# Eight operand blocks of an expert layer, moved to other places in the partition

**Profile.** How to read it: one execution, slowest core, us unless ns; L and a number is a source line. 1 busy time by engine, 2 the same in 40 slices (tenths; PEclk the granted TensorE clock), 3 DMA queues, 4 the chain that set the end, 5 groups by cost and what they waited for, 6 DMA issues and landing times.

```text
span 201.9 us, 3388 instructions
## 1 busy us (share of the span) xinstructions
PE 196.8 (98%) x1217; PEld 161.9 (80%) x1217; DVE 135.4 (67%) x311; ACT 91.5 (45%) x189; POOL 5.1 (3%) x16
## 2 busy tenths in 40 slices
PE   8999999999999999999999999999999999999993
PEld 7846746646555769897999999999999999999993
DVE  0675553347448897976967787878778687876543
ACT  2341535305305576575643635455463645544240
POOL 7200000000000000000000000000000000000000
PEclk9999999999999999999999999999999999999999
DMA  6999999999999999400889594592799600000003
GB/s 228 388 412 411 404 402 400 406 407 403 406 412 412 406 415 419 176 2 0 29 176 191 124 227 19 202 147 11 283 73 28 22 5 0 0 0 0 3 0 91
DMA packets 11312, 41.09 MB, mean 204 GB/s; under 512 B 1376, under 2 KB 2592, under 8 KB 11296
## 3 DMA queue, kind: packets, MB, share of 16 engines
q1 hardware_dynamic: 11168, 40.76, 65.7%
q10 hardware_dynamic: 128, 0.11, 0.2%
HBM read 39.03 MB, written 0.46 MB: 196 GB/s over the span
## 4 chain that ended last, share of the span: by engine, by line
PE 93%; DMA 2%; ACT 1%; DVE 1%; issue 1%; DVEq 0%
PE scores L961 30%; PE ptb L997 18%; PE ob L1067 10%; PE scores L1095 10%; PE ob L961 8%; PE ptb L864 2%; DMA front<-xw 2%; PE mb L1055 2%; PE scores L864 1%; PE tail L1116 1%; PE ob L1078 1%; PE ptb L925 1%; ACT probs L481 1%; PE ptb L891 1%; DVE rows L857 1%; PE ob L915 1%
## 5 line engine op out<-in xcount | busy, mean ns | idle before, releaser
L509 ACT CAST hhi<-rows 128x448 fp32r<-128x448 f32 (+1 forms) x33 | 18.2, 555 | 51.0 <-DVE rows L795 46.7
L801 DVE TENSOR_TENSOR hlo<-rows,hhi 128x448 fp32r<-128x448 f32 (+1 forms) x33 | 20.1, 611 | 19.0 <-ACT hhi L509 18.7
L961 PE MATMUL scores<-x2hi,whi 128*128 128x448 f32 (+1 forms) x116 | 30.4, 343 | 0.2 <-issue 0.2
L961 PE MATMUL scores<-x2lo,whi 128*128 128x448 f32 (+1 forms) x116 | 29.9, 338 | 0.0
L961 PE MATMUL scores<-x2hi,wlo 128*128 128x448 f32 (+1 forms) x116 | 29.7, 337 | 0.0
L680 DVE TENSOR_TENSOR wlo<-ring,whi 128x768 fp32r<-128x768 f32 x28 | 26.8, 957 | 2.6
L429 ACT CAST whi<-ring 128x768 fp32r<-128x768 f32 x28 | 23.3, 831 | 0.0
L997 PE MATMUL ptb<-hhi,wlo 128*128 128x448 f32 (+1 forms) x68 | 23.3, 342 | 0.0
L997 PE MATMUL ptb<-hlo,whi 128*128 128x448 f32 (+1 forms) x68 | 23.2, 341 | 0.0
L997 PE MATMUL ptb<-hhi,whi 128*128 128x448 f32 (+1 forms) x68 | 23.2, 341 | 0.0
L961 PEld LDWEIGHTS scores<-x2hi,whi 128*128 128x128 f32 x116 | 20.4, 188 | 2.2 <-issue 0.6
(11 more groups left out here) (219 smaller groups left out, 265.8 us busy)
## 6 DMA issues: line engine op xcount, KB each, us to landing
rows<-ctx_n SPq DMA_DIRECT2D x24, 512.0 KB, 11.7
ring<-ctx_t SPq DMA_DIRECT2D x24, 500.0 KB, 7.6
ring<-wffn SPq DMA_DIRECT2D x14, 768.0 KB, 9.3
rows<-w32T SPq DMA_DIRECT2D x6, 224.0 KB, 11.4
front<-xw SPq DMA_DIRECT2D x1, 768.0 KB, 4.5
first<-wffn SPq DMA_DIRECT2D x1, 768.0 KB, 14.5
first<-wffn SPq DMA_DIRECT2D x2, 384.0 KB, 15.6
wkv<-wproj SPq DMA_DIRECT2D x1, 512.0 KB, 9.9
```

Source lines behind the costliest of these rows:

```text
L509: act.copy(hhi[b % 2][:, t], hid[b % 2][:, t]).then_inc(hhi_done, 1)
L801: dve.tensor_tensor(hlo[b % 2][:, t], hid[b % 2][:, t], hhi[b % 2][:, t].bitcast(F32), ALU.subtract).then_inc(hlo_done, 1)
L961: ins = mm(dst, w[k], xx[:, k, t], start=n == 0, stop=n == 3 * KD - 1)
```

**Starting point.**

| | before |
|---|---|
| median of 3 runs | 203.87 us (203.54 to 204.26) |
| profiled execution, its own time | 203.69 us |
| profiled execution, span | 201.9 us |
| TensorE products busy | 196.8 us (98%), 1217 instructions |
| weight loads busy | 161.9 us (80%) |
| VectorE busy | 135.4 us (67%) |
| ScalarE busy | 91.5 us (45%) |
| granted TensorE clock | 1.0 in the profiled execution |
| chain that ended last | TensorE 93%, DMA 2%, others below |
| its largest lines | L961 scores 30%, L997 ptb 18%, L1067 ob 10%, L1095 scores 10%, L961 ob 8% |

**Computes.**

```python
x = x + attention(layernorm(x), ctx, ...)
h = layernorm(x)
probs = softmax(h @ router_w.T); w = top_p_weights(probs, 0.9)
for e in range(8):
    g = silu(h @ gate_w[e].T)
    u = h @ up_w[e].T
    out = out + (g * u @ down_w[e].T) * w[:, e:e + 1]
x = x + out
```

**Change tried.** Six gaps are allocated, and each of the two blocks of x2hi and of x2lo gets four unused elements behind it, so that the eight moving blocks of 1792 bytes (seven times 256) begin at eight different places of 256 bytes; before, by their sizes, all eight began at one. What is allocated behind them moves on by 448 bytes. No instruction is added, removed or reordered.

```diff
-        x2hi = sb("x2hi", [P, KD, TOK], F32R)
-        x2lo = sb("x2lo", [P, KD, TOK], F32R)
-        hhi = [sb(f"hhi{i}", [P, TOK], F32R) for i in range(2)]
-        hlo = [sb(f"hlo{i}", [P, TOK], F32R) for i in range(2)]
+        gap_x2hi = sb("gap_x2hi", [P, 56])
+        x2hi = sb("x2hi", [P, KD, TOK + 4], F32R)[:, :, 0:TOK]
+        gap_x2lo = sb("gap_x2lo", [P, 4])
+        x2lo = sb("x2lo", [P, KD, TOK + 4], F32R)[:, :, 0:TOK]
+        hhi, hlo = [], []
+        for i, (before_hi, before_lo) in enumerate(((0, 12), (16, 8))):
+            if before_hi:
+                sb(f"gap_hhi{i}", [P, before_hi])
+            hhi.append(sb(f"hhi{i}", [P, TOK], F32R))
+            sb(f"gap_hlo{i}", [P, before_lo])
+            hlo.append(sb(f"hlo{i}", [P, TOK], F32R))
         ident = sb("ident", [P, P])
```

**Effect.** Slower: a run takes 0.74% more time than it did.

| | before | changed |
|---|---|---|
| median (4 runs each) | 203.92 us | 205.31 us (204.95 to 205.65) |
| ratio | 1 | 1.0074 (95%: 1.0058 to 1.0091) |
| profiled execution, its own time | 203.69 us | 205.05 us |
| profiled execution, span | 201.9 us | 203.2 us |

The changed kernel is slower by 0.74%, about 1.4 us. (The ratio compares all the runs; it is not the quotient of the two medians.) First the page of the changed kernel: the busy line, the granted clock in 40 slices, and the start of the chain of waits.

The account below looks back on a forecast made before the run. It took TensorE to bound the stage from about 95 us (chain of waits 93% TensorE); with unchanged products and a fixed pitch the terms summed to 0 us, giving 203.8 us, range 202.6 to 204.8.

Parts of the forecast that it names:

- the pitch prices the change: From about 95 us to the end TensorE is always busy, so the change costs what one product's pitch costs.
- nothing else is touched: Only addresses move: 492 products of 448 columns and 144 of 224 stay, VectorE and ScalarE have idle time; sum 0 us.
- Two places, one pitch: Key projection and expert blocks, at different places, both start products 200 ns apart, so 13 ns looked fixed per product.
- The split of 200 ns into 187 for 448 columns and 13 fixed: Expert products: 256 columns start 120 ns apart, so 0.417 ns a column; 448 need 187 ns, 13 ns left over.
- whichever block is read: Expert products reading x2hi, x2lo, hhi or hlo all start 200 ns apart, one pitch for all eight blocks.
- The way to slower: Two of eight places cost 13 ns more, a quarter of 636 products pays: 2.1 us, 206.0 us; slower had chance 0.16.
- the lever: Places adding or removing 13 ns a product: 2.1 us slower, or 4.2 us faster; chances slower 0.16, faster 0.20.

**Why the prediction was wrong.**

The main cause of the loss: the step from one TensorE product of 448 columns to the next (its pitch) depends on where the moving operand begins relative to the weights that are loaded beside it. Call a start address modulo 256 bytes a place, and the operand's place minus that of the weights their distance, again modulo 256. Before, every one of the eight blocks stood 64 bytes past the weights, and that is a distance with the shortest pitch found, 200.0 ns. The change spread the blocks over other distances; the mean pitch rose to 203.2 ns, and 492 products of 448 columns times 3.2 ns are 1.6 us, against 1.49 us more in the 28 units that use such products and 1.4 us in the median. At distances of 64 and 96 bytes the distance alone set the pitch, wherever the pair lay; at 0 and 32 bytes it did not (see the open points below).

- That TensorE bounds this part, and that the pitch prices the change: right. It was busy throughout and listed no wait in the units of 448 tokens, which took 103.72 us instead of 102.23. The span grew by 1.3 us; the expert part had begun 0.18 us earlier in that execution.
- That nothing else is touched (no instruction, VectorE and ScalarE with slack): right. The casts to hhi and the subtractions to hlo took 555 and 611 ns in both kernels.
- "Two places, one pitch", the step that failed. The prediction compared the key projection of the attention part, whose operand stands at another place, read 200 ns for it as for the eight blocks, and concluded that 13 ns of the pitch are a fixed cost of each product and the change is worth 0 us. It asked only where the moving operand stands, never where the weights stand. And it read the 200 ns from first and last starts given to 0.1 us: over five steps that reading is uncertain by some 20 ns a step, and the effect is 2 to 7. The finer timeline of the same kernel, key projection and the product behind it:

```profile
18.50 1.37 PE L915 MATMUL mb<-whi,wlo 128*128 128x448 f32 x6
19.71 0.63 PE L925 MATMUL ptb<-wlo,whi 128*112 128x256 f32 x4
```

  1.21 us for six is 202 ns, and the start times themselves read 199, 207, 203, 202, 203 ns. Its operand stands at 128, its weights at 128: another distance, and another pitch. Products alone with both at 128 took 202.7 ns. The evidence was there and said the opposite.
- The split of 200 ns into 187 for 448 columns and 13 fixed is not shown either. It was drawn through two pitches, 200 ns and the 120 ns of products of 256 columns, and two points fit any line. Products of 224 columns start 112 ns apart (from 90.24 to 90.80 us, five steps, in the kernel before), and by them the same working would leave 24 ns.
- That all eight blocks share one pitch "whichever block is read" was true and proved nothing: before the change all eight begin at the same place.
- The way to slower that it named (two of the eight places cost one more step of 13 ns, 206.0 us) had the right sign and looked to the addresses, but to the place of a block by itself and not to its distance from the weights. Its mean, a quarter of 13 ns or 3.3 ns a product, is near the measured 3.2 by luck: no place or distance tried raised the mean pitch by more than 6.7 ns.
- The range began at 202.6 and ended at 204.8 us. It left no room for the lever that the prediction had itself worked out, at 206.0 us one way and 199.7 the other.

What was tested: with all eight blocks 32 bytes further, the kernel took 1.0129 of the time before, at 205.3 ns a product; with the weights moved by the same 32 bytes as well, 200.0 ns came back and the ratio was 1.0017. With the blocks as in the change and the weights alone moved by 160 bytes, the pitch fell to 201.8 ns and the ratio to 1.0034 (201.9 ns had been worked out from products run alone). With everything but such products left out, the changed kernel's sequence of places took 203.1 ns a product once it had run through. So the place of a block by itself is not it, and neither is the step from block to block.

The Trainium skill, in "SBUF — State Buffer", section "Who interferes with whom", gives TensorE two independent read ports, one for the moving operand and one for the weight load, and says that it never waits on anyone. If so, their addresses should not matter, as was forecast; the pitches of 200 ns at a distance of 64 bytes and 205 ns at 96, at eight places each, show that they do, so the measurement decides.

What stays open:

- How load and operand interfere. With weights of 64, 32 and 16 columns other places were cheap, but some still cost up to 6.7 ns.
- What sets the pitch at distances of 0 and 32 bytes. Of seven distances that were reached both by moving the operand and by moving the weights, five gave one pitch and these two did not. The kernels show it too: in the key projection operand and weights always stand at one place, distance 0, and its pitch was 203 ns with both at 128 and 207 ns in the run in which both had moved to 32.
- Why the products of 224 columns lost nothing. The first four units, done in halves of 224 tokens, took 17.67 us before and after the change, and 17.66 us with all eight blocks 32 bytes further.

**What to carry to other kernels.**

Where TensorE runs back to back, the relative places of moving operand and weights (modulo 256 bytes) are worth up to 3% of the pitch of 448-column fp32r products with weights of 128 columns; hold one good distance for all products rather than spreading the blocks. Distances of 64 and 160 bytes gave 200.0 ns whichever of the two was moved. With weights of 32 columns instead of 128 the pitch at a distance of 64 bytes rose from 200.0 to 206.0 ns, the most of the six places tried, so measure for the shape at hand. A gap ahead of one tile moves everything allocated behind it, so that an edit of another tile can cost as much; print the addresses and compare. Before calling two pitches equal, work out how finely the view resolves a step.

**What the runs showed that was not expected.**

- The pitch is deterministic to 1 or 2 ns and repeats unit by unit (3660 and 3653 ns in turn in the changed kernel), so that a difference of 1% shows in one trace.
- With everything but such products left out, settled pitches of products from one place lie between 200.0 and 206.7 ns, none below 200.0, at any place and with weights of 128 to 16 columns.
- Mixed places are no simple mean of single ones: with the weights at 128, places 0 and 192 in turn gave 200.0 ns, though place 0 alone gave 203.9; places 0 and 64 in turn gave 206.7, though 64 alone gave 202.2.
